# Attention on one Trainium2 core: a matmul of all rows and columns ahead of each matmul of row maxima in the first five chunks

## Chip, core and metric

The kernel runs on one core of a Trainium2 chip, in one launch. The metric is the device time of that launch in microseconds, lower is better. PE is TensorE, PEld its weight loads, DVE VectorE, ACT ScalarE, POOL GpSimd and SP the engine that issues most of the DMAs. The granted clock of PE is given as a share of 2.4 GHz: 1.00 is 2.4 GHz and 0.50 is 1.2 GHz.

## What is computed

The reference is one transformer layer on x of shape (4, 2048, 256): causal attention with 16 heads of 16 dimensions whose keys and values come in 4 groups, a layer norm, a mixture of experts with a shared expert, and a second layer norm. The change touches the attention alone:

```
q = rope((x @ Wq + bq) as 16 heads)          # k, v: 4 groups, each used by 4 heads
scores = einsum('bhtd,bhsd->bhts', q, k) / 4
probs = softmax(where(causal, scores, -inf))
out = einsum('bhts,bhsd->bhtd', probs, v) @ Wo + bo
```

## The kernel before

For each of the four batches the program runs `project` (q, k, v), `attend`, `route`, `shared` and, one batch later, `routed`, with a barrier of all engines between the stages. So whatever `attend` takes longer or shorter passes on to the end.

`attend` works on 16 chunks in the order of the table `CHUNKS`; a chunk is one group of four heads and 512 queries. The first five are (0,0), (1,0), (0,1), (0,2), (0,3), as group and query block. Two streams of work run through PE.

The first stream finds the row maxima. A **unit** is one matmul of 128 queries of one head against up to 512 keys (`maximum`, line 574, tile mx). It uses 48 rows of the array: q and k are split into two halves of 16 bits, so 16 dimensions make 48 rows. Even heads lie in rows 0 to 63 and odd heads in rows 64 to 127, and units come in neighbouring pairs of an even and an odd head. The last unit of a row of queries is followed by two small matmuls of 64 rows and 128 and 64 columns, which add the causal mask (line 578). There are three banks for mx; ahead of a unit PE waits until DVE has reduced the unit three before (`s_red`). DVE takes the maximum of each unit (line 777) and, when a chunk has all its units, makes the row of maxima (lines 786 to 790), which PE transposes (line 589), ACT copies and four DMAs of SP write into two further rows of the queries (line 552).

The second stream is made of **steps**, one for each 128 keys of a chunk, 160 in a batch. A step has two times two matmuls of scores (line 600, 50 rows, again even and odd head), two exponentials on ACT (line 680), a causal mask on POOL for the diagonal steps (line 750), and, two steps later, four matmuls of values of all 128 rows and 32 columns each, in fp32 (line 615; the trace counts each as two). Scores have two banks, values one.

A plan that is made ahead of the program sets how many units stand in each step: 24 units of chunks 0 and 1 come before step 0 (called the opening here). In steps 0 to 23 there are 5, 3, 2, 30, then 3, 4, 3, 1, 5, 5, 5, then 22, then 3, 3, 4, 1, then 4, 5, 5, 4, 5, 4, 4, and 22 units. Steps 3, 11 and 23 are called the bursts. These 176 units are the ones of the first five chunks; chunks 5 to 15 have the other 464. Inside a step the units are spread around the first scores, the values and the second scores.

Of the kernel before, what the change touches and what calls it, by code (L numbers as in the profile page):

```python
# [15 lines left out]
P = 128  # L16
# [30 lines left out]

FIRST, LIMIT, RATE, CARRY = 8, 96, 1.35, 800
VALUES = "values"
ORDER = ((0, 0.35), (VALUES, 0.6), (1, 1.0))  # L50


# [368 lines left out]
def attend(nc, sb, pb, sems, retire, b, qs, ks, vs, attn, id32, id16, idb, fut,  # L421
# [10 lines left out]
    NP, NSC, NMX = 4, 2, 3  # L432
# [6 lines left out]
    done = []  # L439
# [13 lines left out]
    def reduce_time(n):  # L453

        return units[n][5] / 0.96 + 100
# [4 lines left out]
    n = first  # L460
    for k, (c, j) in enumerate(steps):
# [3 lines left out]
        while n < len(units) and (n < due or (reduced < share and n < done[c] + LIMIT)):  # L465
            reduced, n = reduced + reduce_time(n), n + 1
# [10 lines left out]
    def outputs_due(k):  # L477

        c, j = steps[k]
        return [c - 1] if j == SKEW and c else []  # L480
# [20 lines left out]
    with ph:  # L501
# [7 lines left out]
        mx = [pb(f"mx{n}", [P, CH], f32, ph) for n in range(NMX)]  # L509
# [11 lines left out]
        at = attn[:, :].rearrange("p (i c) -> p i c", c=D)  # L521

        def qcol(c, pair):

            return (QGR[c] * 2 + pair) * T + QCH[c] * CH

        def kcol(c):

            return QGR[c] * T

        def first_query(k):

            c, j = steps[k]
            return max(0, j - TPC * QCH[c]) * P

        def diagonals(k):

            return sum(j >= TPC * QCH[c] for c, j in steps[:k + 1])

        ph2 = ExitStack()  # L540
        with ph2:
            block = ph2.enter_context(nc.Block())

            @block.sync
            def _(sp):
                if adds:
                    sp.dma_start(acc[:, :], acc_dram[b % 2]).then_inc(s_acc, 16)
                for c in range(len(done)):
                    sp.wait_ge(s_ex, rows_at[c] + 1)
                    for h in range(HPG):  # L550
                        to, row = qcol(c, h // 2), h % 2 * HALF + M_ROW
                        sp.dma_start(qs[row:row + 2, to:to + CH], mt[c % 2][2 * h:2 * h + 2, :]).then_inc(s_m[c % 2], 16)
                    if splits:

                        if c == 0:
                            sp.wait_ge(s_set, 1)
                        for n in range(2):
                            for at in range(2 * c, 2 * c + 2):
                                sp.dma_start(x_slots[n].rearrange("(p r) c -> p (r c)", p=P)[:, at * TPC * XROW:(at + 1) * TPC * XROW],
                                             empty[:, :]).then_inc(s_zero, 16)  # L560
                for n in range(2):
                    sp.wait_ge(s_m[n], 16 * HPG * len(done) // 2)
                if splits:
                    sp.wait_ge(s_zero, 16 * 4 * len(done))

            @block.tensor
            def _(pe):
                def maximum(n):
                    c, tt, h, _n, c0, w, last = units[n]
                    at, lo = unit_at[n], h % 2 * HALF  # L570
                    if at >= NMX:
                        pe.wait_ge(s_red, at - NMX + 1)
                    q0 = qcol(c, h // 2) + tt * P
                    mm = nc.tensor.matmul(mx[at % NMX][:, 0:w], qs[lo:lo + M_ROW, q0:q0 + P],  # L574
                                          ks[lo:lo + M_ROW, kcol(c) + c0:kcol(c) + c0 + w], start=True, stop=not last)
                    if last:
                        for half in range(2):
                            mm = nc.tensor.matmul(mx[at % NMX][:, w - P + half * HALF:w], idb[lo:lo + HALF, half, :],  # L578
                                                  fut[lo:lo + HALF, half, half * HALF:P], start=False, stop=half == 1)
                    mm.then_inc(s_mx, 1)  # L580

                def maximum_rows(c):
                    at = rows_at[c]
                    pe.wait_ge(s_mrow, c + 1)
                    if at >= NSC:
                        pe.wait_ge(s_ex, at - NSC + 1)
                    out = sc[at % NSC][:, 0, :].bitcast(f16)
                    for tt in range(TPC):
                        mm = nc.tensor.transpose(out[0:2 * HPG, tt * P:(tt + 1) * P],
                                                 mrow[c % 2][:, tt * HPG:(tt + 1) * HPG, :].rearrange("p a b -> p (a b)"), id16[:, :])  # L590
                    mm.then_inc(s_sc, 1)

                def scores(k, pair):
                    c, j = steps[k]
                    r, at = first_query(k), score_at[k, pair]
                    if at >= NSC:
                        pe.wait_ge(s_ex, at - NSC + 1)
                    for par in range(2):
                        lo = par * HALF
                        mm = nc.tensor.matmul(sc[at % NSC][:, par, 0:CH - r], ks[lo:lo + M_ROW + 2, kcol(c) + j * P:kcol(c) + (j + 1) * P],  # L600
                                              qs[lo:lo + M_ROW + 2, qcol(c, pair) + r:qcol(c, pair) + CH], start=True, stop=True)
                    mm.then_inc(s_sc, 1)

                def values(k):
                    c, j = steps[k]
                    r = first_query(k)
                    if j >= TPC * QCH[c]:
                        pe.wait_ge(s_msk, diagonals(k))
                    else:
                        pe.wait_ge(s_ex, score_at[k, HPG // 2 - 1] + 1)  # L610
                    if j == 0:
                        if c:
                            pe.wait_ge(s_oe, c)
                    for h in range(HPG):
                        mm = nc.tensor.matmul(pv[32 * h:32 * h + 32, r:CH], vs[:, QGR[c], j, :], pt[k % NP][:, h, r:CH],  # L615
                                              start=(j == 0), stop=(k in ends), tile_position=(0, 32 * h))
                    mm.then_inc(s_pv, 1)

                def outputs(c):
                    at = output_at[c]  # L620
                    pe.wait_ge(s_oe, c + 1)
                    if at >= NMX:
                        pe.wait_ge(s_red, at - NMX + 1)
                    for tt in range(TPC):
                        mm = nc.tensor.transpose(mx[at % NMX][:, tt * P:(tt + 1) * P], ot[:, tt * P:(tt + 1) * P], id32[:, :])
                    mm.then_inc(s_mx, 1)

                for n in range(first):
                    maximum(n)
                for c in first_rows:  # L630
                    maximum_rows(c)
                rows = []
                for k, (c, j) in enumerate(steps):
                    us = list(plan[k][0])
                    count = len(us)
                    if j == 0:
                        pe.wait_ge(s_m[c % 2], 16 * HPG * (c // 2 + 1))

                    for op, share in ORDER:
                        if op == VALUES:  # L640
                            if k >= SKEW:
                                values(k - SKEW)
                        else:
                            scores(k, op)
                        while us and (count - len(us) + 0.5) / count <= share:
                            maximum(us.pop(0))
                    for x in rows:
                        maximum_rows(x)
                    rows = plan[k][1]
                    for x in outputs_due(k):  # L650
                        outputs(x)
                for k in range(len(steps) - SKEW, len(steps)):
                    values(k)
                outputs(len(done) - 1)
# [868 lines left out]
```

## Time and profile before

| what | value |
|---|---|
| time, median of 3 runs | 3521.86 us (3516.26 to 3522.1) |
| the profiled execution: its time, its span | 3514.88 us, 3513.1 us |
| mean granted clock of PE | 0.855 |
| busy: PE, DVE, ACT, POOL | 2628.2 (75%), 2419.0 (69%), 1900.9 (54%), 1672.0 us (48%) |
| units, line 574: count, busy | 2560, 841.8 us |
| reductions, line 777: count, busy, mean | 2560, 1392.6 us, 604 ns |

The shares are means over stages with different limits, so the attention is read by itself, stretch by stretch. A stretch of the trace that holds a known set of steps runs from the first matmul of scores of its first step to that of the step after its last. The end of a matmul in the trace includes the time until its results have left the array, so what a matmul costs in a dense stream is read from start to start.

### The profile page before, as it was taken

To read this page: it belongs to the slowest core of one execution; us is meant where nothing else is said; L and a number is where in the kernel's file an instruction comes from. 1 tells how busy PE (TensorE), PEld (TensorE's weight loads), DVE (VectorE), ACT (ScalarE), POOL (GpSimd) and SP (SyncE) were. 2 spreads that over 40 slices of the span, in tenths; PEclk is the share of its full clock that TensorE was granted. 3 is DMA by queue.
4 is the path that set the end of the run, shared out by engine and by line. 5 is a ranking of instruction groups with operands and counts; after the bars stand their busy time and mean duration, and the time that the engine had idled before them with its cause. 6 is when DMAs were issued, how large, how long until landed. Compare 5 with 4: busy or idle time off the path is not lost. (4 is left out here: it accounts for less than half of the span.)

```text
span 3513.1 us, 66409 instructions
## 1 busy us (share of the span) xinstructions
PE 2628.2 (75%) x23052; PEld 1285.2 (37%) x23052; DVE 2419.0 (69%) x5855; ACT 1900.9 (54%) x3061; POOL 1672.0 (48%) x1655
## 2 busy tenths in 40 slices
PE   5999987689999677589998677569998877757200
PEld 3222234432223356432223256432223246656200
DVE  7789865588996547778887257688988355767300
ACT  4357774436777447536766437544766634756200
POOL 5233345612323530424567740043557856548687
PEclk8689998868999899968999789877989888989655
DMA  1322343100100338311234527611124437989755
GB/s 60 126 91 109 118 181 142 54 13 30 45 30 37 146 123 232 109 48 60 79 52 58 146 83 218 206 38 46 74 61 57 61 138 236 317 228 290 183 76 82
DMA packets 251198, 393.62 MB, mean 112 GB/s; under 512 B 20976, under 2 KB 219888, under 8 KB 247792
## 3 DMA queue, kind: packets, MB, share of 16 engines
q1 hardware_dynamic: 173488, 263.50, 22.4%
q0 software_dynamic: 77376, 125.88, 15.8%
q8 instruction: 184, 3.01, 0.4%
q14 instruction: 150, 1.23, 0.1%
HBM read 201.08 MB, written 187.70 MB: 111 GB/s over the span
## 5 line engine op out<-in xcount | busy, mean ns | idle before, releaser
L777 DVE TENSOR_REDUCE mxp<-mx 128x1 f32<-128x512 f32 (+3 forms) x2560 | 1392.6, 604 | 233.0 <-PE mx L578 113.1
L680 ACT ACTIVATE pt<-sc 128x1024 f32<-128x1024 f32 (+3 forms) x1280 | 1096.5, 894 | 643.5 <-PE sc L600 637.9
L574 PE MATMUL mx<-ks,qs 48*128 48x512 f16 (+3 forms) x2560 | 841.8, 393 | 86.8 <-DVE mxp L777 55.8
L615 PE MATMUL pv<-pt,vs 128*32 128x512 f32 (+3 forms) x5120 | 662.3, 592 | 57.0 <-POOL pt L750 54.9
L600 PE MATMUL sc<-qs,ks 50*128 50x512 f16 (+3 forms) x2560 | 630.8, 376 | 47.2 <-ACT pt L680 29.6
L750 POOL TENSOR_SCALAR_AFFINE_SELECT pt<-pt 128x512 f32<-128x512 f32 x256 | 196.6, 769 | 896.8 <-ACT pt L680 895.7
L574 PEld LDWEIGHTS mx<-ks,qs 48*128 48x128 f16 x2560 | 209.9, 96 | 809.7 <-DVE mxp L777 725.3
L1339 DVE COPY wt<-w_all 128x1024 f16 x512 | 216.2, 434 | 167.9 <-issue 133.5
L736 POOL DMA_INDIRECT acc<-y_slots,slot x192 | 298.6, 1555 | 48.1 <-issue 47.5
L727 POOL DMA_INDIRECT x_slots<-x_row,slot x288 | 278.5, 967 | 73.7 <-issue 73.7
L1241 PE MATMUL px<-id,attn 128*128 128x128 f16 x2048 | 143.1, 226 | 191.0 <-DVE xt L1355 108.2
L578 PE MATMUL mx<-fut,idb 64*128 64x128 bf16 (+1 forms) x2048 | 270.6, 226 | 0.0
L600 PEld LDWEIGHTS sc<-qs,ks 50*128 50x128 f16 x2560 | 176.8, 97 | 186.5 <-ACT pt L680 110.8
L578 PEld LDWEIGHTS mx<-fut,idb 64*128 64x128 bf16 x2048 | 195.4, 106 | 82.3 <-issue 38.9
L1241 PEld LDWEIGHTS px<-id,attn 128*128 128x128 f16 x2048 | 123.9, 101 | 220.8 <-issue 157.2
L1260 PE MATMUL z<-xt,wt 128*128 128x128 f16 x3072 | 200.9, 224 | 2.2 <-DVE xt L1355 2.2
L1300 ACT ACTIVATE ys<-o,wc 128x256 f32<-128x256 f32 x512 | 198.4, 470 | 1.2 <-PE o L1272 0.8
L1318 POOL DMA_INDIRECT acc<-y_slots,slot x96 | 154.2, 1606 | 89.4 <-DMA acc<-acc_dram 55.7
L1260 PEld LDWEIGHTS z<-xt,wt 128*128 128x128 f16 x3072 | 185.2, 101 | 3.0 <-DVE xt L1355 3.0
L1272 PE MATMUL o<-wt,hh 128*128 128x256 f16 x1024 | 176.6, 275 | 6.4 <-ACT ys L1300 6.3
L615 PEld LDWEIGHTS pv<-pt,vs 128*32 128x32 f32 x5120 | 104.9, 112 | 201.9 <-POOL pt L750 86.2
L314 POOL MEMSET qt<- 128x512 f32 x12 | 6.3, 529 | 362.3 <-POOLq L118 354.4
(164 smaller groups left out, 3721.6 us busy)
## 6 DMA issues: line engine op xcount, KB each, us to landing
attn<-x_slots SPq DMA_DIRECT2D x128, 576.0 KB
y_slots<-ys SPq DMA_DIRECT2D x128, 512.0 KB
x_slots<-empty SPq DMA_DIRECT2D x64, 576.0 KB, 4.9
w_all<-w_dram SPq DMA_DIRECT2D x16, 2304.0 KB, 19.9
w_dram<-w_out POOLq DMA_DIRECT2D x12, 768.0 KB, 4.0
xs<-xt SPq DMA_DIRECT2D x16, 512.0 KB, 4.2
xin<-x SPq DMA_DIRECT2D x16, 512.0 KB, 6.4
acc_dram<-x SPq DMA_DIRECT2D x4, 2048.0 KB, 6.2
```

The lines of the kernel that those rows point to most:

```text
L574: mm = nc.tensor.matmul(mx[at % NMX][:, 0:w], qs[lo:lo + M_ROW, q0:q0 + P], ks[lo:lo + M_ROW, kcol(c) + c0:kcol(c) + c0 + w], start=True, ...
L578: mm = nc.tensor.matmul(mx[at % NMX][:, w - P + half * HALF:w], idb[lo:lo + HALF, half, :], fut[lo:lo + HALF, half, half * HALF:P], start= ...
L600: mm = nc.tensor.matmul(sc[at % NSC][:, par, 0:CH - r], ks[lo:lo + M_ROW + 2, kcol(c) + j * P:kcol(c) + (j + 1) * P], qs[lo:lo + M_ROW + 2 ...
L615: mm = nc.tensor.matmul(pv[32 * h:32 * h + 32, r:CH], vs[:, QGR[c], j, :], pt[k % NP][:, h, r:CH], start=(j == 0), stop=(k in ends), tile_ ...
L680: nc.scalar.activation(pt[k % NP][:, 2 * pair:2 * pair + 2, r:CH], sc[at % NSC][:, :, 0:CH - r], ACT.Exp, scale=DH ** -0.5).then_inc(s_ex, 1)
L727: nc.gpsimd.indirect_dma_start(x_slots[(b - 1) % 2], bass.IndirectOffsetOnAxis(slot[(b - 1) % 2][:, i, k:k + 1], 0), xr[:, i, :], None).th ...
L736: nc.gpsimd.indirect_dma_start(acc[:, i * D:(i + 1) * D], None, y_slots[b % 2], bass.IndirectOffsetOnAxis(slot[b % 2][:, i, k:k + 1], 0), ...
L777: nc.vector.reduce_max(mxp[c % 2][:, piece, col:col + 1], mx[at % NMX][:, 0:w], AX.X).then_inc(s_red, 1)
L1241: mm = nc.tensor.transpose(px[q // 2][:, q % 2 * CH + t * P:q % 2 * CH + (t + 1) * P], xh_[:, g % NXG, t, q * P:(q + 1) * P], id16[:, :])
L1260: mm = nc.tensor.matmul(z[g % 2][:, t * P:(t + 1) * P], w[:, c, wh, :], xt_[g % 2][:, xh * C + c, t * P:(t + 1) * P], start=(k == 0), stop ...
L1300: nc.scalar.activation(ys[d % NYS][:, t, :], o[d % 2][t // 2][:, t % 2 * D:(t % 2 + 1) * D], ACT.Copy, scale=wc[:, d * TPC + t:d * TPC + t ...
L1339: nc.vector.tensor_copy(wt[n % NW][:, :], w_all[:, bass.ds(expert[n], 1), :].rearrange("p o c -> p (o c)")).then_inc(s_wt, 1)
```

## The change

Ahead of each unit of the first five chunks (`done[WARM]` is the count of units up to and with chunk 4, 176) PE runs one more matmul into the unit's bank. Its weights are the 128 by 128 identity in 16 bits, its moving operand 256 columns of all 128 rows of the keys. The unit's own matmul starts its accumulation anew, so what the added one wrote is overwritten or never read.

```diff
+WARM = 4
...
                     if at >= NMX:
                         pe.wait_ge(s_red, at - NMX + 1)
                     q0 = qcol(c, h // 2) + tt * P
+                    if n < done[WARM]:
+
+                        nc.tensor.matmul(mx[at % NMX][:, 0:2 * P], id16[:, :], ks[:, kcol(c):kcol(c) + 2 * P], start=True, stop=True)
                     mm = nc.tensor.matmul(mx[at % NMX][:, 0:w], qs[lo:lo + M_ROW, q0:q0 + P],
                                           ks[lo:lo + M_ROW, kcol(c) + c0:kcol(c) + c0 + w], start=True, stop=not last)
```

The program has 704 matmuls more, 176 in each batch, each with a weight load; the other engines' orders are as before. On PE at the start of the opening of the first batch (mx0 and mx1 are banks, the number after the underscore is the stage; line 574 is line 579 in the changed file, 578 is 583) there stands before:

```order
L574 MATMUL mx0_2<-ks_1,qs_1 128x128
L578 MATMUL mx0_2<-fut_0,idb_0 128x128
L578 MATMUL mx0_2<-fut_0,idb_0 128x64
L574 MATMUL mx1_2<-ks_1,qs_1 128x128
L578 MATMUL mx1_2<-fut_0,idb_0 128x128
L578 MATMUL mx1_2<-fut_0,idb_0 128x64
```

And on the same engine at the same place now (line 578 is the added matmul):

```order
L578 MATMUL mx0_2<-ks_1,id16_0 128x256
L579 MATMUL mx0_2<-ks_1,qs_1 128x128
L583 MATMUL mx0_2<-fut_0,idb_0 128x128
L583 MATMUL mx0_2<-fut_0,idb_0 128x64
L578 MATMUL mx1_2<-ks_1,id16_0 128x256
L579 MATMUL mx1_2<-ks_1,qs_1 128x128
L583 MATMUL mx1_2<-fut_0,idb_0 128x128
L583 MATMUL mx1_2<-fut_0,idb_0 128x64
```

Each unit of 320 columns has become one of 576, in four matmuls for three. On PE, after the opening, a pair of units of 512 keys that are not the last of their row stood side by side (mx0 and mx1 below) before:

```order
L574 MATMUL mx0_2<-ks_1,qs_1 128x512
L574 MATMUL mx1_2<-ks_1,qs_1 128x512
L574 MATMUL mx2_2<-ks_1,qs_1 128x512
L578 MATMUL mx2_2<-fut_0,idb_0 128x128
L578 MATMUL mx2_2<-fut_0,idb_0 128x64
```

On the same engine, the same units now:

```order
L578 MATMUL mx0_2<-ks_1,id16_0 128x256
L579 MATMUL mx0_2<-ks_1,qs_1 128x512
L578 MATMUL mx1_2<-ks_1,id16_0 128x256
L579 MATMUL mx1_2<-ks_1,qs_1 128x512
L578 MATMUL mx2_2<-ks_1,id16_0 128x256
L579 MATMUL mx2_2<-ks_1,qs_1 128x512
L583 MATMUL mx2_2<-fut_0,idb_0 128x128
L583 MATMUL mx2_2<-fut_0,idb_0 128x64
```

Between the two units of a pair, and between a mask and the next unit, there is now a matmul that uses all 128 rows.

## Rows read from the trace of the kernel before

**Rows 1.** Busy time by stretch, second batch: opening, steps 0-2, 3, 4-10, 11, 12-22, 23, 24-25.

```profile
core 0: us, PE busy (x) PEld busy (x) DVE busy (x) ACT busy (x) POOL busy (x), PEclk, DMA share, GB/s
715.20:725.30 10.10, 9.11 (x72) 5.37 (x72) 9.28 (x25) 0.00 (x0) 0.00 (x0) 0.50 0.00 1
...
730.60:738.70 8.10, 8.04 (x50) 3.03 (x50) 5.90 (x13) 4.76 (x6) 2.49 (x4) 0.50 0.05 20
738.70:754.20 15.50, 13.93 (x75) 5.26 (x74) 13.93 (x29) 1.24 (x3) 2.14 (x3) 0.61 0.03 10
754.20:773.20 19.00, 17.66 (x144) 6.12 (x142) 15.95 (x34) 12.80 (x17) 7.37 (x9) 0.78 0.11 41
773.20:786.60 13.40, 12.44 (x48) 3.15 (x47) 12.01 (x23) 2.15 (x3) 0.00 (x0) 0.61 0.00 1
786.60:814.30 27.70, 25.46 (x207) 7.81 (x206) 24.52 (x47) 19.03 (x23) 9.32 (x11) 0.94 0.10 39
814.30:828.80 14.50, 13.30 (x48) 3.16 (x45) 13.05 (x23) 2.96 (x3) 0.00 (x0) 0.60 0.00 0
828.80:837.30 8.50, 7.91 (x39) 1.72 (x39) 4.92 (x11) 3.33 (x4) 1.60 (x2) 0.50 0.05 18
```

**Rows 2.** The same view, first batch: opening, steps 0-2, 4-10, 12-22.

```profile
73.90:84.00 10.10, 9.11 (x72) 5.37 (x72) 9.24 (x25) 0.00 (x0) 3.44 (x5) 0.50 0.45 158
...
89.40:97.60 8.20, 8.11 (x52) 3.05 (x54) 5.93 (x13) 4.75 (x6) 1.47 (x3) 0.50 0.71 284
...
113.40:134.80 21.40, 20.23 (x143) 6.87 (x141) 16.48 (x34) 12.90 (x17) 7.80 (x8) 0.67 0.28 111
...
148.00:182.40 34.40, 30.62 (x206) 8.96 (x206) 24.80 (x47) 19.13 (x23) 12.47 (x12) 0.75 0.32 116
```

**Rows 3.** The same view, third and fourth batch: opening, steps 4-10, 12-22 of each.

```profile
1503.10:1513.20 10.10, 9.11 (x72) 5.36 (x72) 9.26 (x25) 0.00 (x0) 0.00 (x0) 0.50 0.57 209
...
1542.20:1561.40 19.20, 17.86 (x143) 6.18 (x141) 15.97 (x34) 12.75 (x17) 11.37 (x14) 0.77 0.16 63
...
1574.90:1603.10 28.20, 25.57 (x207) 7.86 (x206) 24.50 (x48) 19.04 (x23) 16.02 (x18) 0.94 0.20 75
...
2334.90:2344.90 10.00, 9.10 (x72) 5.34 (x72) 9.22 (x25) 0.00 (x0) 0.00 (x0) 0.50 0.58 211
...
2373.50:2390.90 17.40, 16.06 (x143) 5.83 (x141) 15.81 (x34) 12.54 (x17) 10.94 (x13) 0.90 0.18 69
...
2404.40:2432.60 28.20, 25.53 (x207) 7.87 (x206) 24.50 (x48) 19.04 (x23) 16.16 (x18) 0.94 0.20 75
```

**Rows 4.** PE in order of time (start, us, line): 256 columns at 1.2 GHz.

```profile
555.12 0.64 PE L898 MATMUL wp<-wo_w,ah 128*128 128x256 f16 x2
555.54 0.42 PE L898 MATMUL wp<-wo_w,al 128*128 128x256 f16 x1
```

**Rows 5.** PE in order of time: 256 columns at 2.4 GHz.

```profile
616.28 0.38 PE L1053 MATMUL o<-w_all,hh 128*128 128x256 f16 x2
616.50 0.27 PE L1053 MATMUL o<-w_all,hl 128*128 128x256 f16 x1
```

**Rows 6.** PE in order of time, attention, 1.2 GHz: two matmuls of scores.

```profile
89.49 0.61 PE L600 MATMUL sc<-qs,ks 50*128 50x512 f16 x2 [4.35 <-DMA qs<-mt]
```

**Rows 7.** PE in order of time, attention, 1.2 GHz: a unit, values, a unit.

```profile
148.56 0.61 PE L574 MATMUL mx<-ks,qs 48*128 48x512 f16 x1
149.10 1.93 PE L615 MATMUL pv<-pt,vs 128*32 128x512 f32 x8
150.96 0.60 PE L574 MATMUL mx<-ks,qs 48*128 48x512 f16 x1
```

**Rows 8.** PE in order of time, attention, 2.4 GHz: a unit, values, a unit.

```profile
249.60 0.39 PE L574 MATMUL mx<-ks,qs 48*128 48x512 f16 x1
249.91 1.07 PE L615 MATMUL pv<-pt,vs 128*32 128x512 f32 x8
250.91 0.39 PE L574 MATMUL mx<-ks,qs 48*128 48x512 f16 x1
```

## The prediction, made before the changed kernel ran

> **What bounds the kernel now.** I read the attention stretch by stretch, and in each the DVE column, the PE column and the granted clock [rows 1 to 3]. The first five chunks take from 715.2 to about 829 us in the second batch. Of that, the opening and steps 0 to 2 run at 1.2 GHz (clock 0.50) in front of a serial chain: unit, reduction, row of maxima, DMA, scores. In the bursts DVE sets the pace: 13.93 of 15.5, 12.01 of 13.4 and 13.05 of 14.5 us busy, at a clock of 0.60 or 0.61 [rows 1]. In the steps between, DVE is busy 15.95 of 19.0 and 24.52 of 27.7 us, and the pace depends on the clock: steps 4 to 10 take 21.4 us at 0.67, 19.0 at 0.78, 19.2 at 0.77, 17.4 at 0.90; steps 12 to 22 take 34.4 at 0.75 and 27.7 to 28.2 at 0.94 [rows 1 to 3]. So there is something to win from a faster clock: 4 and 7 us in the first batch, 1 to 2 in the others, and little in the bursts.
>
> **What an added matmul costs.** It has three prices.
>
> Its columns. Two matmuls of 256 columns take 0.42 us from start to start at 1.2 GHz [rows 4] and 0.22 at 2.4 [rows 5], so one takes 0.21 or 0.11, and a column 0.83 or 0.42 ns. For 704 that is 148 or 77 us of PE.
>
> The lost overlap. Two matmuls of 512 columns on the two halves of the rows end together after 0.61 us [rows 6], which is what one takes by itself [rows 7]: the halves work at the same time. A matmul on all 128 rows between them makes them follow one another. From here on I count every unit at its full width.
>
> The change of shape. At 2.4 GHz a unit of 512 columns (0.22) holds up the values by 0.31, and the four matmuls of values (four passes of 512 columns, 0.85 to 0.88) hold up the next unit by 1.00 [rows 8]: about 0.09 on the way from half the rows to all of them and 0.12 to 0.15 back. At 1.2 GHz it is 0.54 for 0.43 and 1.86 for 1.71, so 0.11 and 0.15 [rows 7]. Each added matmul goes there and back. I take 0.20 us at 2.4 and 0.25 at 1.2, which is near these rows. The bounds are 0 (the values also differ in their 32 columns, which might be the whole reason) and 0.27. The Trainium skill (TensorEngine Tiling, Tiling Modes, Key Properties) says that a change of tiling mode, other than a change of tile, drains the engine, which speaks against this change; with the rows' price for it the sum below stands, without it 704 times 0.2 us of PE, 141 us, would fall away.
>
> **The sum, stretch by stretch.** PE's need is all columns of the stretch at 0.83 or 0.42 ns, plus 0.25 or 0.20 for each unit, plus 0.25 for each set of values. Where it exceeds DVE's time, PE sets the time. PE waits for a free bank ahead of the added matmul now; behind that wait stand scores and values in its order, and ACT, POOL's masks and DVE wait for those.
>
> Opening: 24 units, 24 x 256 added columns, 6656 of units and 24 x 192 of masks make 17,408. At 1.2 GHz that is 14.5, with 6.0 for the shape 20.5 us, in place of 10.1. In all four batches this stretch is at 0.50 from its first to its last moment although PE is busy 9.1 of 10.1 us [rows 1 to 3]. I take 1.2 GHz here: plus 10.5 with the last reduction. Nothing hides it, since step 0 needs the DMA that follows it.
>
> Steps 0 to 2: 13,056 columns (10 units, their masks, scores, one set of values): 10.9 + 2.5 + 0.25 = 13.6 us at 1.2 GHz, in place of 8.1 [rows 1] or 8.2 [rows 2]: plus 5.5.
>
> Bursts: 24,832, 20,992 and 20,864 columns with 30, 22 and 22 units. At 2.4 GHz the need is 16.6, 13.4 and 13.3 us, at 1.2 GHz 28.5, 23.3 and 23.1; today they take 15.5, 13.4 and 14.5 [rows 1]. So nothing but 1 us at 2.4, and 31.5 more at 1.2. Today's 0.60 or 0.61 means that 78% of the bursts is at 1.2 GHz. The added columns keep more of the array at work, so I expect less, but with a PE that is already the last to finish no slack covers a slow stretch. I take the middle between none and 78%: 1 + 0.39 x 30.5 = plus 13.
>
> Steps 4 to 10 and 12 to 22: 33,280 and 60,544 columns with 26 and 42 units, 7 and 11 sets of values. At 2.4 GHz the need is 20.8 and 36.4, together 57.2 us. Today the two take 55.8, 46.7, 47.4 and 45.6 in the four batches [rows 1 to 3]. These steps have values in all of them, and the clock is mostly high there today, so I take 2.4 GHz throughout: plus 1.4, 10.5, 9.8 and 11.6, together 33. At 1.2 GHz they would need 99.9, another 43 in each batch.
>
> Steps 24 and 25 have no added matmul and are at 0.50 in 8.5 us [rows 1]; I leave them as they are.
>
> In all: 4 x 16 + 4 x 13 + 33 = 149 us. On the profiled execution's 3514.88 that is 3664; the median of the runs stands 7.0 higher, so I predict **3671**. Work after chunk 4 moves as a whole, and the barriers hand the delay on.
>
> **The rivals.** First, the added work lifts the clock to 2.4 GHz from the first unit on and holds it. The opening then needs 7.3 + 4.8 = 12.1 (plus 2.5 with its tail), steps 0 to 2 7.7 (minus 0.3), the bursts plus 1, the steps between plus 33 in all, and steps 24 and 25 some 4 less: 4 x (2.5 - 0.3 + 1 - 4) + 33 = about 30, so 3552. Against it speaks a busy PE at 0.50 in all four openings [rows 1 to 3]; for it, that this PE is busy with less than half the rows. The Trainium skill (TensorE: Matmul & The Clock Gate, Part 1) says that the low clock is the default and that activity of the engine lifts it; by that rule the opening would need 12.1 in place of 20.5, which is this rival's largest term.
>
> Second, and on the other side, **faster**: the clock is lifted as in the first rival, and full rows and half rows follow each other without a loss. It decides on the price of the shape: below about 0.1 us there and back, half of what I take, the first rival's plus 30 turns negative. At zero the opening is set by DVE again (9.5, minus 0.5), steps 0 to 2 fall to DVE's 6.3 (minus 1.8), the steps between come to the fourth batch's 45.6 (minus 10.2, 1.1, 1.8 and 0), and steps 24 and 25 lose 3.5: minus 36 in all, 3486. Against it: 0.31 for a unit of 0.22 and 1.00 for values of 0.88 [rows 8].
>
> Third, the clock stays low for half of the bursts and of the steps between: 4 x (16 + 16) + 33 + 4 x 21.5 = 247, so 3769; all of it at 1.2 GHz would be near 400, 3921. For it: serial units fill the array with half rows one after another, where pairs filled both halves. Against it: in steps with values the clock rises today.
>
> Fourth, the matmuls are not there, or hide in PE's idle time: then 3522. They are in PE's order, and PE's need exceeds today's time in the opening even at 2.4 GHz, so this has little.
>
> **How the numbers follow.** The forecast, 3590 to 3770 with its clock shares and shape price varied, has 0.68; the first rival and what lies between 0.13; low clock above 3770 0.11; faster 0.05; no change 0.03. The range from 3545 to 3770 leaves out 0.19 to 0.20: what is above, faster, none, and a little. A difference within 0.2% (7 us) can't be told from none here: faster 0.05, same 0.03, slower 0.92.
>
> **What would show it.** The opening at 0.50 and near 20 us, and the start of step 0 10 us later in its batch; units in a dense stretch 0.5 us apart at 2.4 and 0.8 to 0.9 at 1.2; an added matmul that starts 0.1 after its predecessor's columns are through; DVE idle in steps 12 to 22, waiting for line 579, and these steps at 36 us. I am wrong if the opening shows 1.00, if the steps between take under 50 us a batch, or if a unit follows the added matmul after 0.11 us.

## The result, and the profile after

The changed kernel takes 3808.59 us (median of 4 runs, 3767.23 to 3839.45) against 3519.06 us for the one before in the same comparison: a ratio of 1.0795, with a 95% interval of 1.0758 to 1.0831. One of the four runs, 3839.45, was in a slower state; the ratio compares the other three. The profiled execution took 3803.03 us, 288.2 more than the 3514.88 of the profiled execution before. Its mean granted clock is 0.823, down from 0.855. The change is slower, as forecast, but by twice as much, and the time lies outside the range.

The view of busy time by stretch, second batch of the changed kernel. The stretches are those of [rows 1]: opening, steps 0-2, 3, 4-10, 11, 12-22, 23, 24-25; the columns are the same.

```profile
770.30:790.50 20.20, 19.78 (x96) 8.71 (x95) 10.69 (x25) 0.00 (x0) 0.00 (x0) 0.50 0.00 1
796.00:810.00 14.00, 14.00 (x62) 4.55 (x62) 6.54 (x13) 4.86 (x6) 2.97 (x4) 0.50 0.03 12
810.00:837.10 27.10, 27.10 (x104) 9.00 (x104) 16.69 (x30) 1.24 (x3) 1.65 (x3) 0.50 0.02 6
837.10:875.30 38.20, 38.20 (x170) 10.82 (x169) 17.60 (x33) 13.47 (x17) 7.35 (x9) 0.50 0.06 21
875.30:897.30 22.00, 22.00 (x70) 5.98 (x69) 14.16 (x23) 2.05 (x2) 0.00 (x0) 0.50 0.00 0
897.30:951.50 54.20, 54.20 (x247) 14.17 (x246) 26.82 (x48) 20.68 (x24) 9.28 (x11) 0.62 0.05 20
951.50:971.30 19.80, 19.80 (x67) 5.49 (x66) 14.46 (x23) 2.43 (x3) 0.00 (x0) 0.60 0.00 1
971.30:978.30 7.00, 6.41 (x38) 1.56 (x39) 4.39 (x9) 3.33 (x4) 1.60 (x2) 0.67 0.00 0
```

From step 0 to step 23 PE is busy in the whole of every stretch. Before, PE and DVE were about equally busy in the bursts (13.93 and 13.93, 12.44 and 12.01, 13.30 and 13.05 us in [rows 1]), so that DVE set the pace there, as the prediction has it, can't be read from its busy time; the waits show it. What DVE waited for PE in step 3 of the second batch, before (us in total, times, the longest):

```profile
DVE mxp L777 <- PE mx L574: 2.2, 2, 1.3
```

The same in the changed kernel:

```profile
DVE mxp L782 <- PE mx L579: 7.8, 15, 2.2
...
DVE mxp L782 <- PE mx L583: 4.6, 12, 0.8
```

Before, the reductions had to wait for PE only twice; now it is 27 times, 12.4 us in all, and the stretch went from 15.5 to 27.1. And the clock is 0.50 from the opening through step 11, where steps 4 to 10 had 0.78 before. Now the same view of the first batch, steps 3, 4-10, 11 and 12-22:

```profile
114.10:141.20 27.10, 27.10 (x103) 8.97 (x102) 16.70 (x30) 1.24 (x3) 2.83 (x3) 0.50 0.22 87
141.20:171.60 30.40, 30.40 (x168) 9.78 (x167) 16.93 (x33) 13.47 (x17) 7.85 (x8) 0.69 0.20 79
171.60:185.60 14.00, 14.00 (x71) 5.21 (x69) 13.03 (x24) 2.05 (x2) 0.00 (x0) 0.94 0.00 1
185.60:237.70 52.10, 52.10 (x249) 13.73 (x248) 26.73 (x48) 20.69 (x24) 12.50 (x12) 0.65 0.21 77
```

Step 11, the same instructions, takes 14.0 us at 0.94 here and 22.0 at 0.50 in the second batch. The third batch is like the first there, the fourth like the second. So PE's own speed sets the time now, and the clock decides between two prices for one piece of work.

The costliest groups of the page, changed kernel. Line 579 is the unit, 578 the added matmul, 782 the reduction:

```profile
L782 DVE TENSOR_REDUCE mxp<-mx 128x1 f32<-128x512 f32 (+3 forms) x2560 | 1433.2, 605 | 484.0 <-PE mx L583 247.4
...
L578 PE MATMUL mx<-ks,id 128*128 128x256 f16 x704 | 259.2, 368 | 6.2 <-PEq L120 6.2
```

The reductions are as long as before (605 ns, 604 before), but DVE stood idle ahead of them for 484.0 us in place of 233.0, most of it for PE. That is 251 us more, beside the 288 us of the whole. It is a sum over the whole program, so it names who waits, and the stretches name where.

PE in order of time in step 3 of the first batch, at 1.2 GHz (start, us, line):

```profile
116.10 0.61 PE L579 MATMUL mx<-ks,qs 48*128 48x512 f16 x1
116.64 0.40 PE L578 MATMUL mx<-ks,id 128*128 128x256 f16 x1
116.97 0.61 PE L579 MATMUL mx<-ks,qs 48*128 48x512 f16 x1
```

The same in step 11 of that batch, at 2.4 GHz:

```profile
172.18 0.39 PE L579 MATMUL mx<-ks,qs 48*128 48x512 f16 x1
172.50 0.28 PE L578 MATMUL mx<-ks,id 128*128 128x256 f16 x1
172.72 0.39 PE L579 MATMUL mx<-ks,qs 48*128 48x512 f16 x1
```

From start to start, a unit of 512 columns holds up the added matmul by 0.54 us at 1.2 GHz and 0.32 at 2.4. With the 0.43 and 0.22 that its columns take, that is 0.11 and 0.10 more. The added matmul of 256 columns holds up the next unit by 0.33 and 0.22 us, for 0.21 and 0.11 of columns: 0.12 and 0.11 more. So the change of shape costs 0.23 us there and back at 1.2 GHz and 0.21 at 2.4, close to the 0.25 and 0.20 taken from the values. The Trainium skill (TensorEngine Tiling (Array Packing), Tiling Modes, Key Properties) says that a change of tiling mode drains the engine; the trace agrees, with 0.10 to 0.12 us for each change.

The weight loads (PEld) of the second and third of these matmuls in step 3 show what the price is made of:

```profile
116.63 0.10 PEld L578 LDWEIGHTS mx<-ks,id 128*128 128x128 f16 x1 [0.44 <-DVE mxp L782]
116.96 0.10 PEld L579 LDWEIGHTS mx<-ks,qs 48*128 48x128 f16 x1 [0.22 <-issue]
```

Each load starts with its own matmul (116.64 and 116.97) and takes 0.10 us. The reduction named behind the first was not what it waited for, as DVE had none running from 116.16 to 116.74. A load and the columns behind it, 0.10 + 0.43 and 0.10 + 0.21 us, make up 0.53 of the 0.54 and 0.31 of the 0.33; at 2.4 GHz the loads take 0.09 to 0.10 as well. So by these sizes nearly all of the price is a weight load that stands in the open, which fits its being about the same at both clocks. At half height, below, the load runs beside the matmul before it.

### The profile page after: what moved, and what is told of

The parts are those of the page before. It is cut to its first block and busy times, and to the rows that moved or that the text cites. A ratio compares the mean times of both kernels' runs of the same rounds, so it can differ in the third digit from the quotient of the medians.

```text
span 3801.2 us, 67817 instructions
## 1 busy us (share of the span) xinstructions
PE 2952.1 (78%) x23756; PEld 1375.4 (36%) x23756; DVE 2461.0 (65%) x5855; ACT 1907.2 (50%) x3061; POOL 1675.6 (44%) x1655
## 5 line engine op out<-in xcount | busy, mean ns | idle before, releaser
L782 DVE TENSOR_REDUCE mxp<-mx 128x1 f32<-128x512 f32 (+3 forms) x2560 | 1433.2, 605 | 484.0 <-PE mx L583 247.4
L579 PE MATMUL mx<-ks,qs 48*128 48x512 f16 (+3 forms) x2560 | 900.7, 398 | 57.7 <-DVE mxp L782 37.8
L620 PE MATMUL pv<-pt,vs 128*32 128x512 f32 (+3 forms) x5120 | 677.6, 605 | 54.9 <-POOL pt L755 53.2
L605 PE MATMUL sc<-qs,ks 50*128 50x512 f16 (+3 forms) x2560 | 655.6, 383 | 41.7 <-ACT pt L685 24.2
L583 PE MATMUL mx<-fut,idb 64*128 64x128 bf16 (+1 forms) x2048 | 282.7, 228 | 0.0
L578 PE MATMUL mx<-ks,id 128*128 128x256 f16 x704 | 259.2, 368 | 6.2 <-PEq L120 6.2
L578 PEld LDWEIGHTS mx<-ks,id 128*128 128x128 f16 x704 | 72.2, 103 | 292.6 <-issue 137.3
```

Source lines behind the costliest of these rows:

```text
L578: nc.tensor.matmul(mx[at % NMX][:, 0:2 * P], id16[:, :], ks[:, kcol(c):kcol(c) + 2 * P], start=True, stop=True)
L782: nc.vector.reduce_max(mxp[c % 2][:, piece, col:col + 1], mx[at % NMX][:, 0:w], AX.X).then_inc(s_red, 1)
```

## The experiments

All times of stretches below run from start to start as above; sums are over the four batches. The theory going in: each added matmul costs a change of shape and the overlap of its pair, the columns themselves little, and the clock sets the size. The rivals: the columns are the cost; the clock alone is the cost; the cost lies in one part of the five chunks.

### Where in the program the loss is

Added matmuls in the opening alone:

```diff
-                    if n < done[WARM]:
+                    if n < first:
```

> Only the 24 units of the opening have an added matmul (96 of 704). If the loss is PE's need in each stretch by itself, the opening costs 20.1 us in place of 10.0 and nothing else moves: 40 us in all, 3559. If a slower opening also leaves a lower clock behind it, more.

Measured: 3553.03 us against 3516.57, ratio 1.0107 (1.0076 to 1.0139). The opening is 20.1 us in all four batches, at 0.50 throughout, and what follows is about as before (in the second batch steps 0 to 2 8.1 us, step 3 15.5 at 0.61). That is the first of the two cases expected: the opening's price of about 10 us a batch passes on nearly whole, and it doesn't pull the clock of the later steps down.

Everywhere but in the opening:

```diff
-                    if n < done[WARM]:
+                    if first <= n < done[WARM]:
```

> The opening has none, the 152 units in steps 0 to 23 have theirs (608 of 704). If the parts add up: 3808 minus 40, 3768 us, with the same 14 us for steps 0 to 2 and 27 for step 3.

Measured: 3742.16 us against 3516.57, ratio 1.0646 (1.0613 to 1.0678). Steps 0 to 2 took 14.0 us and step 3 27.1 in every batch, just as with the opening's matmuls in place. The later steps took somewhat less than in the changed kernel, since in this execution the clock was high for longer: steps 12 to 22 took 39.5 us at 0.94 in the second batch, where the changed kernel had 54.2 at 0.62. The loss is in both parts, six sevenths of it after the opening. The two parts, 36 and 226 us, make 262, some 27 less than the whole; by the stretches, the difference is the clock in steps 12 to 22 (187.6 us in all, 218.2 in the changed kernel).

### What of an added matmul costs

The same 256 columns, on the unit's own half of the rows:

```diff
-  nc.tensor.matmul(mx[at % NMX][:, 0:2 * P], id16[:, :], ks[:, kcol(c):kcol(c) + 2 * P], start=True, stop=True)
+  nc.tensor.matmul(mx[at % NMX][:, 0:2 * P], id16[lo:lo + HALF, :],
+                   ks[lo:lo + HALF, kcol(c):kcol(c) + 2 * P], start=True, stop=True)
```

> The added matmul uses only the 64 rows that its own unit uses, with the same 256 columns. So half rows and full rows no longer alternate, and the two units of a pair can overlap again; the columns stay. If the stops between shapes and the lost overlap make the loss: 3530 to 3600 us, the opening about 13 us in place of 20, step 3 about 17 in place of 27. If the columns by themselves make it (704 times 0.21 us at 1.2 GHz): 3665 us or more, the opening near 15 to 16.

Measured: 3513.34 us against 3513.13, ratio 0.9997 (0.9982 to 1.0012). The 288 us are gone, which is less time than the 3530 to 3600 expected. The view by stretch, second batch: opening, steps 0-2, 3, 4-10.

```profile
712.20:723.50 11.30, 10.81 (x96) 7.46 (x92) 9.76 (x25) 0.00 (x0) 0.00 (x0) 0.50 0.01 2
728.90:736.30 7.40, 7.35 (x62) 3.90 (x63) 5.93 (x13) 4.80 (x7) 2.12 (x3) 0.65 0.00 0
736.30:752.60 16.30, 15.03 (x101) 6.76 (x103) 14.25 (x29) 1.19 (x3) 2.53 (x4) 0.64 0.05 20
752.60:774.80 22.20, 21.29 (x173) 8.73 (x170) 16.25 (x34) 13.04 (x17) 7.35 (x9) 0.73 0.10 36
```

With as many matmuls and columns as in the changed kernel, the opening takes 1.2 us more than before in place of 10, and step 3 0.8 in place of 11.6. PE in order of time, in its opening (1.2 GHz) and its step 3 (2.4 GHz):

```profile
713.26 0.31 PE L579 MATMUL mx<-ks,qs 48*128 48x128 f16 x1
713.26 0.39 PE L577 MATMUL mx<-ks,id 64*128 64x256 f16 x1
...
739.93 0.28 PE L577 MATMUL mx<-ks,id 64*128 64x256 f16 x1 [0.41 <-DVE mxp L782]
740.05 0.27 PE L579 MATMUL mx<-ks,qs 48*128 48x256 f16 x1
740.16 0.25 PE L583 MATMUL mx<-fut,idb 64*128 64x128 bf16 x2
```

The weight load of that unit of 740.05:

```profile
739.94 0.10 PEld L579 LDWEIGHTS mx<-ks,qs 48*128 48x128 f16 x1
```

In the first two rows a unit and the added matmul of its neighbour in the other half start at the same moment. In the third and fourth a unit starts 0.12 us after its added matmul, the 0.11 of 256 columns and hardly more: its load started 0.11 us ahead of it, beside the added matmul. There are as many weight loads (of 64 rows in place of 128) and as many matmuls into the unit's own bank as in the changed kernel, so neither of these by itself is the loss. It belongs to the full height: the change of shape, and the pairs that no longer overlap. The equal time is a balance, though. Over the four batches the opening takes 5 us more than before, steps 3 to 10 take 10 and steps 12 to 22 take 6 more; steps 0 to 2, 11, 24 and 25 take 12 less, and the rest of the program 9 less. Half-row matmuls in both halves in place of one of full height, which would set these two apart, were not tried.

Full height, 32 columns in place of 256:

```diff
-  ... mx[at % NMX][:, 0:2 * P], id16[:, :], ks[:, kcol(c):kcol(c) + 2 * P] ...
+  ... mx[at % NMX][:, 0:32], id16[:, :], ks[:, kcol(c):kcol(c) + 32] ...
```

> The added matmul keeps its 128 rows and its place, but has 32 columns instead of 256. Stops between shapes and the serial order stay, 224 columns (0.19 us at 1.2 GHz, 0.09 at 2.4) go. If stops and serial order are most of the price: 3680 to 3740 us, with a clock as low as in the changed kernel or lower; opening 20.1 minus 24 times 0.19, 15.6 us. If the columns are the price: 3540 us.

Measured: 3744.29 us, ratio 1.0642 (1.0579 to 1.0705). Opening and steps 4-10 of its second batch:

```profile
760.70:776.50 15.80, 15.38 (x96) 8.70 (x95) 10.59 (x25) 0.00 (x0) 0.00 (x0) 0.50 0.01 2
...
815.60:849.00 33.40, 33.40 (x170) 10.88 (x169) 17.68 (x33) 13.46 (x17) 7.35 (x9) 0.50 0.06 24
```

An eighth of the columns still costs 231 us. The working of the prediction gives 16.0 us for this opening (12,032 columns at 0.83 ns, 6.0 for the shape); 15.8 were measured. In steps 4 to 10 the clock is at 0.50 in all four batches, so part of the 231 is the clock; it is no measure of the columns that are gone.

Full height, 512 columns:

```diff
-  ... mx[at % NMX][:, 0:2 * P], id16[:, :], ks[:, kcol(c):kcol(c) + 2 * P] ...
+  ... mx[at % NMX][:, 0:4 * P], id16[:, :], ks[:, kcol(c):kcol(c) + 4 * P] ...
```

> The added matmul has 512 columns instead of 256. If nothing but PE's need changes and the clock stays where it is: 150 us more at 1.2 GHz, about 3950, opening 25 us. If more work on all rows lifts the clock in the steps, steps 4 to 10 and 12 to 22 come to 24 and 41 us in place of 34 and 54 and the time falls under 3780 although there is more to do.

Measured: 3737.44 us, ratio 1.0623 (1.0554 to 1.0691). Twice the columns, and 60 to 71 us *less* than the changed kernel (by the ratios and by the medians; the intervals don't meet). Second batch, opening, steps 0-2, 3, 4-10:

```profile
773.10:798.20 25.10, 24.63 (x96) 8.70 (x95) 10.74 (x25) 0.00 (x0) 0.00 (x0) 0.50 0.00 1
803.60:819.80 16.20, 16.20 (x62) 4.61 (x62) 6.63 (x13) 4.86 (x6) 3.00 (x4) 0.50 0.03 10
819.80:839.70 19.90, 19.90 (x102) 7.38 (x101) 16.00 (x30) 1.24 (x3) 1.63 (x2) 1.00 0.02 8
839.70:865.40 25.70, 25.54 (x170) 8.60 (x169) 17.12 (x33) 13.36 (x17) 7.36 (x9) 1.00 0.08 31
```

The opening and steps 0 to 2 cost more, as more columns must at 1.2 GHz. But the clock rises: it is at 1.00 from the start of step 3 here and in the third batch, rises in steps 4 to 10 in the other two, and stays at 1.00 until step 25. The columns have a price (15.8, 20.2 and 25.1 us for the opening with 32, 256 and 512 of them, all at 0.50), but they are not what makes the size of the loss: with more of them the clock is higher, and that is worth more than they take.

One added matmul for each pair, ahead of the even head alone, so that the pair itself still overlaps:

```diff
-                    if n < done[WARM]:
+                    if n < done[WARM] and h % 2 == 0:
```

> Only the even head of each pair has an added matmul, so 352 of the 704 go, and a pair's two units stand side by side again. By PE's need with the overlap back: a pair of 512 keys that is not the last of its row costs 0.87 us at 1.2 GHz in place of 1.73, the opening 13 to 14 us, in all 3580 to 3650. If each added matmul costs the same wherever it stands, half of the loss is left: 3663.

Measured: 3568.78 us, ratio 1.0143 (1.0098 to 1.0189). Half the matmuls cost 56 us, not half of 288, and less than was expected. The opening is 12.3 us, and steps 4 to 10 are about 22 (0.78 in the second batch). So the price isn't in proportion to the count. In the opening, at 0.50 with and without, one matmul for each pair costs 2.2 us and two cost 10.1: the second, the one that parts the two units, brings most of the loss. Part of this is slack: before, DVE was busy 9.28 of the opening's 10.1 us, where PE's 11,264 columns, two halves side by side, need an estimated 4.7. Without the second matmul steps 4 to 10 are at 0.74 to 0.78, near the clock of [rows 1]; half of the added matmuls are gone too, so the run does not tell which of the two keeps the clock.

### Whether the clock makes the size

The changed kernel with twelve matmuls of 512 columns and all rows in PE's wait between the opening and step 0 (the bank they write is free there, and nothing reads them):

```diff
+                pe.wait_ge(s_red, first - NMX + 1)
+                for _ in range(FILL):
+                    nc.tensor.matmul(mx[first % NMX][:, 0:CH], id16[:, :], ks[:, 0:CH], start=True, stop=True)
```

> The changed kernel, and in the 5.4 us in which PE waits for the row of maxima ahead of step 0, twelve matmuls of 128 rows and 512 columns into a free bank. If the clock is what makes the loss and the added matmuls can hold 2.4 GHz once it is there: steps 0 to 2 take 8 to 9 us in place of 14, step 3 about 17 in place of 27, and the time is 3670 to 3730. If the clock falls back at once, or the clock is not what costs: step 3 stays at 27 us and the time within 10 us of the changed kernel's.

Measured: 3760.91 us, ratio 1.0699 (1.0641 to 1.0756), which lies between the two cases expected. PE in order of time, the twelve:

```profile
781.78 4.41 PE L640 MATMUL mx<-ks,id 128*128 128x512 f16 x12
```

And the view by stretch, second batch, steps 0-2, 3, 12-22:

```profile
786.10:794.50 8.40, 8.40 (x63) 3.62 (x62) 6.31 (x13) 4.78 (x6) 2.48 (x4) 1.00 0.01 2
794.50:819.00 24.50, 24.50 (x102) 8.51 (x101) 16.43 (x30) 1.24 (x3) 2.14 (x3) 0.59 0.03 13
...
879.30:942.60 63.30, 63.30 (x247) 14.94 (x246) 27.18 (x48) 20.83 (x24) 9.27 (x11) 0.50 0.05 17
```

The twelve lift the clock, and steps 0 to 2 fall from 14.0 to 8.4 us. But it is back at 1.2 GHz for most of step 3 in all four batches, while PE is busy all of the time. So the miss of the prediction isn't a late start of the clock: this stream of alternating shapes did not hold it through step 3. Nor does the stream rule the high clock out: in this same run step 11 was at 0.94 in the third batch (14.0 us) and steps 12 to 22 were at 0.94 in the fourth (39.5 us).

The same with twenty more ahead of the opening:

```diff
+                for _ in range(KICK):
+                    nc.tensor.matmul(mx[0][:, 0:CH], id16[:, :], ks[:, 0:CH], start=True, stop=True)
```

> As the run before, and twenty matmuls of 128 rows and 512 columns ahead of the opening too (6 to 8.5 us a batch). If the clock is the cause: the opening at 2.4 GHz takes 12 to 13 us in place of 20, so the kick pays for itself about and the time is that of the run before within 15 us. If not: 3808 plus 25 to 34.

Measured: 3765.18 us, ratio 1.0711 (1.0624 to 1.0798), which can't be told from the run without them. The openings take 70.3 us in all in place of 80.6, where 12 to 13 each were expected, at a clock of 0.61 to 0.65: in the second batch it is 1.00 for the first 3 us and 0.50 for the last 12, so it falls back inside the opening too.

512 columns, and the twelve ahead of step 0:

```diff
-  ... mx[at % NMX][:, 0:2 * P], id16[:, :], ks[:, kcol(c):kcol(c) + 2 * P] ...
+  ... mx[at % NMX][:, 0:4 * P], id16[:, :], ks[:, kcol(c):kcol(c) + 4 * P] ...
...
+                for _ in range(FILL):
+                    nc.tensor.matmul(mx[first % NMX][:, 0:CH], id16[:, :], ks[:, 0:CH], start=True, stop=True)
```

> The fill (twelve), and full rows with 512 columns ahead of each of the 176 units. Without the fill the batches differ in when the clock rises (in steps 0 to 2, 3 or 4 to 10) and stay at 1.00 from there. If the fill lifts it for good ahead of step 0: per batch 25.1 for the opening, 9.3 for steps 0 to 2, and in all batches the 19.9, 25.7, 15.7, 41.9, 15.9 and 5.2 us that the wide run had at 1.00; 69 us less than the wide run, 3668. If wide matmuls do not hold the clock in step 3: above 3710.

Measured: 3662.54 us against 3515.06, ratio 1.0424 (1.0397 to 1.0451), 6 below the number expected. Second batch, steps 0-2, 3, 4-10, 11, 12-22, 23:

```profile
775.80:785.20 9.40, 9.40 (x63) 3.57 (x62) 6.43 (x13) 4.86 (x6) 2.57 (x4) 1.00 0.03 13
785.20:805.10 19.90, 19.90 (x102) 7.39 (x101) 16.20 (x30) 1.23 (x3) 2.05 (x3) 1.00 0.03 10
805.10:830.80 25.70, 25.54 (x170) 8.62 (x169) 17.12 (x33) 13.35 (x17) 7.35 (x9) 1.00 0.08 31
830.80:846.50 15.70, 15.70 (x72) 5.11 (x72) 13.77 (x24) 2.05 (x2) 0.00 (x0) 1.00 0.00 0
846.50:888.40 41.90, 41.74 (x249) 12.27 (x249) 26.71 (x48) 20.82 (x24) 9.26 (x11) 1.00 0.07 26
888.40:904.20 15.80, 15.80 (x67) 4.88 (x66) 14.16 (x23) 2.16 (x3) 0.00 (x0) 1.00 0.00 1
```

All four batches are at 1.00 from step 0 to step 25. The prediction's prices at 2.4 GHz, with 256 columns more for each unit, give 8.8, 19.8, 23.6, 15.8, 40.9 and 15.7, together 124.6; measured are 128.4. So with the clock given the prices hold to 3%, and with the clock at its best the change is still a loss. An estimate for 256 columns at 1.00 from step 0 on: 152 units a batch less 0.107 us, and the opening at 20.1 in place of 25.1, make 4 x (16.2 + 5.0) = 85 less, so about 3578, 63 above the kernel before.

### The fill without the full-height matmuls

The kernel before, with ten of the filling matmuls in that wait and no others:

```diff
+FILL = 10
...
+                pe.wait_ge(s_red, first - NMX + 1)
+                for _ in range(FILL):
+                    nc.tensor.matmul(mx[first % NMX][:, 0:CH], id16[:, :], ks[:, 0:CH], start=True, stop=True)
```

> The kernel before, with ten matmuls of 128 rows and 512 columns in the wait ahead of step 0, and no others. In the changed kernel such a fill took steps 0 to 2 from 14.0 to 8.3 us at a clock of 1.00. If the clock is all that these steps lack: 8.0 us fall to DVE's 6.3, so 4 times 1.7, 7 us less, 3508 to 3512 where the kernel before has 3516. If the fill gets in the way of the transposes or the DMAs, or DVE sets the pace anyway: no change or a little more.

Measured, 12 runs beside 29 of the kernel before: 3507.25 us against 3515.06, ratio 0.9979 (0.9965 to 0.9992). Opening and steps 0-2 of its second batch:

```profile
712.30:722.30 10.00, 9.10 (x72) 5.31 (x72) 9.22 (x25) 0.00 (x0) 0.00 (x0) 0.50 0.01 2
727.80:734.00 6.20, 5.89 (x51) 2.30 (x50) 5.37 (x12) 4.67 (x7) 2.37 (x3) 0.99 0.00 0
```

Steps 0 to 2 fall from 8.1 us at 0.50 [rows 1] to 6.2 at 0.99, and about as much in each batch of this execution; steps 3 to 25 sum to what they took before. Those are 7.0 us in the four batches, nearly all of the 7.8 that the medians differ by. It is a difference of 0.2%, small but clear of its interval.

The same fill, and half-row matmuls of 256 columns ahead of the units of steps 11 and 23 alone:

```diff
+    added = {n for k in BURSTS for n in plan[k][0]}
...
-                    if n < done[WARM]:
-                        nc.tensor.matmul(mx[at % NMX][:, 0:2 * P], id16[:, :], ks[:, kcol(c):kcol(c) + 2 * P], start=True, stop=True)
+                    if n in added:
+                        nc.tensor.matmul(mx[at % NMX][:, 0:2 * P], id16[lo:lo + HALF, :],
+                                         ks[lo:lo + HALF, kcol(c):kcol(c) + 2 * P], start=True, stop=True)
```

> The kernel before with that fill, and an added matmul of 64 rows and 256 columns ahead of each unit of the bursts in steps 11 and 23 alone, on the rows of its own unit. With half rows in all five chunks steps 24 and 25 took 6.5 us in place of 8.6 and step 11 12.5 to 14.1 in place of 13.4, while steps 3 to 10 lost. If the clock after a burst is what is won: another 2 us a batch from steps 24 and 25 and 1 to 2 from step 12, 3495 to 3505. If PE has no room in the bursts: as the fill alone, or some more.

Measured: 3504.61 us, ratio 0.9977 (0.9965 to 0.9990). Steps 24 and 25 take 28.5 us in all in place of 34.3, but the whole can't be told from the fill alone. In this execution the same ten matmuls brought steps 0 to 2 to 6.2 us in the first and fourth batch only; in the other two they took 7.9 at 0.72. So the fill does not lift the clock in time in every batch.

The fill, and half-row matmuls ahead of all units of steps 0 to 23:

```diff
-    added = {n for k in BURSTS for n in plan[k][0]}
+    added = set(range(first, done[WARM]))
```

> The kernel before with the fill, and added matmuls of 64 rows and 256 columns ahead of the 152 units of steps 0 to 23, none in the opening. With them in all five chunks the kernel was equal to the one before (3513 and 3513), with the opening 1.2 us longer in each batch; so without those 5 us and with 5 to 7 from the fill: 3501 to 3505. If what they cost in steps 3 to 10 outweighs what they bring later: 3513 and more.

Measured: 3508.75 us, ratio 0.9984 (0.9970 to 0.9997), above the 3501 to 3505 expected. Steps 24 and 25 gain as in the run before (27.0 us in all), and steps 12 to 22 lose (124.4 for 118.5). Nothing is won over the fill alone.

## Why the prediction was wrong

Changes in us, sums over four batches; measured is the profiled execution after less that before.

| part | predicted | measured |
|---|---|---|
| opening, steps 0 to 2 | +64 | +65 |
| bursts (steps 3, 11, 23) | +52 | +80 |
| steps 4 to 10 and 12 to 22 | +33 | +160 |
| steps 24, 25 | 0 | -5 |
| the rest of the program | 0 | -12 |
| all | +149 | +288 |

The -12 of the rest is spread over the later steps, and no run asks for its cause.

**The prices held**, to within 9%. PE's needs at the prediction's prices, beside what the stretches took at that clock:

| stretch | need at 1.2 GHz | measured at 0.50 | need at 2.4 GHz | measured near 1.00 |
|---|---|---|---|---|
| opening | 20.5 | 20.2 | | |
| steps 0 to 2 | 13.6 | 14.0 | 7.7 | 8.4 (with the fill) |
| step 3 | 28.5 | 27.1 | | |
| steps 4 to 10 | 36.0 | 38.2 | 20.8 | |
| step 11 | 23.3 | 22.0 | 13.4 | 14.0 at 0.94 |
| steps 12 to 22 | 63.7 | 63.3 (with the fill) | 36.4 | 39.5 at 0.94 (none in the opening) |

The change of shape came out at 0.21 and 0.23 us, for 0.20 and 0.25. That nothing hides the opening's share, and that the delay goes to the end, was right too: the run with the opening alone shows it. Of the prediction's signs, the opening at 0.50 and the spacing of the units came out; steps 12 to 22 "at 36 us" did not, they took 52 to 58.

**The step that failed is the clock of the steps between**: "These steps have values in all of them, and the clock is mostly high there today, so I take 2.4 GHz throughout". They took 355.5 us in all, where the needs are 4 x 57.2 = 229 at 2.4 GHz and 4 x 99.9 = 400 at 1.2 (99.7 by the prediction's own terms). By these ends about three quarters of their work ran at 1.2 GHz: (355.5 - 229) / (400 - 229) = 0.74. The granted clock says the same by itself: 0.50 to 0.69 in steps 4 to 10 and 0.57 to 0.65 in steps 12 to 22, which, between the levels 0.50 and 1.00, is 79% of their time at 1.2 GHz. This one term is 127 of the 139 us that are missing. The estimate above for a clock of 1.00 from step 0 on leaves 63 us of the loss, so the clock is most of the 288. The reason given for it was a state of the kernel before, where units came in pairs that filled both halves of the rows; the change takes the pairs apart. The argument for the other outcome stood in the third rival ("serial units fill the array with half rows one after another") and was given too little weight. What happened is that rival's case, a clock low for most of the bursts and of the steps between, 40 us beyond its 3769. Its reason is argued, not shown: with 512 columns the units are just as far apart and the clock is 1.00 in steps 12 to 22, with 32 it is 0.50 in all of steps 4 to 10. So what the runs show is the low clock itself, and that parting the pairs alone does not settle it.

**The same step, smaller, in the bursts**: 39% at 1.2 GHz was taken as the middle between none and today's 78%. They took 254.0 us, between 173 and 300, so some 64% of their work, and by the granted clock 81% of their time, no less than the 78% before. (That 78% is a share of time too; at the prediction's prices it is about two thirds of the work, which its sum did not keep apart.) Step 3 was at 0.50 from end to end in all four batches.

**The first rival**, a lifted clock, fell in the opening: PE is busy 19.78 of 20.20 us at 0.50, and 24.63 of 25.10 with 512 columns. Twelve matmuls of full height and 512 columns in a row did lift it here; the alternating shapes of the openings and of step 3 did not, although PE was busy for 98 to 100% of these stretches. The Trainium skill (TensorE: Matmul & The Clock Gate, Part 1) has the low clock as the default that activity of the engine lifts; the trace agrees for the twelve, and in these stretches a busy PE alone was not enough. The rival's other half, that a lifted clock would hold, is what the run with 512 columns and the fill shows from step 0 to step 25, and what the change with its 256 doesn't. **The second rival**, faster, needed that clock and a price of the shape under 0.1 us there and back; it is 0.21. Only at half height, where there is no change of shape, does the time come down to that of the kernel before, and not below.

**What stays open.** Why the clock was up in step 11 of the first and third batches and down in the second and fourth, with the same instructions; what it is in the added columns that held the clock at 512 and not at 256; and how the loss divides between the change of shape and the lost overlap at 2.4 GHz, beyond what the starts in the trace show.

## What to carry to other kernels

Count what a matmul of another height does to its neighbours before its columns: here 32 columns of full height ahead of every half-height unit cost 231 us, and 256 columns of half height nothing on balance. Where PE becomes the bound, work out its need at both clocks and keep both ends in the range unless a row shows the new stream, not the old one, holding the clock. Work that is to lift the clock belongs into a wait that is there anyway, in long matmuls of one shape and in front of the steps that profit: that gave 0.2%, and full-height work between the units cost 8%.

## What was not expected of the hardware

More work took less time: 512 columns added for each unit gave 3737 us, 256 gave 3809, since only the wider stream was at 1.00 from step 11 to step 25 in every batch. A clock that had been lifted to 1.00 in steps 0 to 2 fell back in step 3 although the trace shows PE busy all through it (24.50 of 24.50 us at 0.59). A change of height cost about one weight load, 0.09 to 0.10 us, at either clock. And 704 matmuls of 256 columns on half the rows left the kernel's time where it was (0.9982 to 1.0012): such an opening took 11.3 us where full height took 20.2, since each could run beside a unit in the other half, and what they cost there and in steps 3 to 10 came back in other steps.
